# The last attention batch routed ahead of its FFN groups, and the first gathers and the last store's wait moved behind the phase barrier

**Profiler page.** The page is one execution under the profiler, slowest core; times in us unless marked ns, Lnnn a source line. Parts: engine busy times, 40 slices in busy tenths (PEclk is TensorE's granted clock), DMA queues, the critical chain, the costliest instruction groups (busy, mean ns, idle before and its releaser), DMA issues. The chain is left out here.

```text
span 2353.9 us, 39125 instructions
## 1 busy us (share of the span) xinstructions
PE 1996.5 (85%) x11898; PEld 1415.1 (60%) x11899; DVE 1291.5 (55%) x3013; ACT 757.3 (32%) x2192; POOL 868.5 (37%) x840
## 2 busy tenths in 40 slices
PE   1988888895699999569999999999999878878876
PEld 1666666663477777447777777777777643333332
DVE  5888888874244444336666777767666622111221
ACT  2323333322222222155544555554555211111110
POOL 5455665633343343142433333333343231211111
PEclk9998999997799999759999999999999989888898
DMA  6422222231133333422211111112222359999996
GB/s 214 153 84 89 88 73 89 86 120 41 45 100 103 104 97 101 145 71 83 78 64 65 64 65 63 65 64 77 96 82 80 105 188 351 357 356 351 361 358 183
DMA packets 129946, 315.30 MB, mean 134 GB/s; under 512 B 33346, under 2 KB 41538, under 8 KB 121604
## 3 DMA queue, kind: packets, MB, share of 16 engines
q1 hardware_dynamic: 102772, 260.64, 31.6%
q0 software_dynamic: 26880, 52.68, 7.8%
q10 hardware_dynamic: 144, 0.03, 0.0%
HBM read 253.13 MB, written 62.33 MB: 134 GB/s over the span
## 5 line engine op out<-in xcount | busy, mean ns | idle before, releaser
L1566 ACT ACTIVATE attn_pr<-attn_score_ps,attn_nmax 128x128 f32<-128x128 f32 x496 | 201.9, 419 | 198.7 <-DVE attn_nmax L1719 198.7
L1677 POOL DMA_INDIRECT list<-attn_pair,attn_pos x192 | 192.2, 1001 | 72.1 <-issue 61.1
L328 PE MATMUL attn_ffn_ps<-attn_xnT_high,attn_wgu_high 128*128 128x256 f32 x704 | 209.1, 297 | 9.2 <-DVE attn_hT_low L1811 8.2
L328 PE MATMUL attn_ffn_ps<-attn_xnT_low,attn_wgu_high 128*128 128x256 f32 x704 | 200.2, 284 | 0.0
L328 PE MATMUL attn_ffn_ps<-attn_xnT_high,attn_wgu_low 128*128 128x256 f32 x704 | 200.0, 284 | 0.0
L300 POOL TENSOR_SCALAR attn_norm_var_eps<-attn_norm_mean_var 128x2 f32<-128x2 f32 x32 | 7.9, 248 | 469.3 <-DVE attn_norm_mean_var L294 469.2
L1964 POOL DMA_INDIRECT out<-routed_ym,routed_place x32 | 50.2, 1569 | 340.9 <-DVE routed_ym L2127 267.4
L527 PE MATMUL wkv_ffn_ps<-wkv_xnT,wkv_wg 128*128 128x256 f32 x512 | 147.6, 439 | 24.9 <-DVE wkv_x L842 23.8
L1719 DVE TENSOR_REDUCE attn_nmax<-attn_score_ps 128x2 f32<-128x256 f32 x248 | 126.3, 551 | 60.2 <-PE attn_score_ps L1408 59.3
L1011 POOL DMA_INDIRECT y<-routed_ys,first_ffn_pair x72 | 74.0, 1028 | 230.3 <-DVE routed_ys L1161 230.3
L328 PE MATMUL routed_gu_ps<-routed_wgu_high,routed_xT_high 128*128 x288 | 126.0, 438 | 36.1 <-POOL first_ffn_wgu_low L968 36.1
(11 more groups left out here) (292 smaller groups left out, 5076.2 us busy)
## 6 DMA issues: line engine op xcount, KB each, us to landing
second_ffn_room<-in_w_gu SPq DMA_DIRECT2D x32, 1408.0 KB, 26.9
routed_wgu_a<-in_w_gu SPq DMA_DIRECT2D x16, 1408.0 KB, 24.4
routed_wgu_b<-in_w_gu SPq DMA_DIRECT2D x16, 1408.0 KB, 27.5
wkv_x<-in_x SPq DMA_DIRECT2D x32, 512.0 KB, 4.1
second_ffn_room<-y SPq DMA_DIRECT2D x32, 512.0 KB, 5.4
second_ffn_room<-in_w_down SPq DMA_DIRECT2D x32, 512.0 KB, 24.4
wkv_vT<-in_ctxT SPq DMA_DIRECT2D x16, 512.0 KB, 4.2
xn<-wkv_xn SPq DMA_DIRECT2D x16, 512.0 KB, 2.8
```

What stands on the lines that cost most here:

```text
L328: ins = nc.tensor.matmul(out, a[i], b[j], start=start and n == 0, stop=stop and n == 2)
L1566: nc.scalar.activation(pr[u % 2][:, a, j:2 * j + 1, :].rearrange("p k t -> p (k t)"), score_ps[:, a, KEYS[j]], ACT.Exp, bias=nmax[u % 2][: ...
L1677: nc.gpsimd.indirect_dma_start(io["list1"], bass.IndirectOffsetOnAxis(ap=pos[b.s][:, j, k:k + 1], axis=0), pair[b.s][:, j, k, :], None, bo ...
```

**Old kernel.**

- median of 3 runs: 2361.2 us (2356.06 to 2362.68)
- profiled execution, its own time: 2355.61 us
- its span: 2353.9 us
- mean granted TensorE clock: 0.931 of full
- TensorE busy: 1996.5 us (85%)
- VectorE / ScalarE / GpSimd busy: 1291.5 / 757.3 / 868.5 us
- DMA, whole span: 315.30 MB, mean 134 GB/s
- DMA, the last seven of 40 slices: 351 to 361 GB/s, the last slice 183

**Task.**

```python
# second layer, cut to what matters
x3      = x2 + tanh(g_xattn[1]) * attention(q=norm(x2), k=ctx, v=ctx)   # causal, 16 heads
xn      = layernorm(x3)
scores  = softmax(xn @ gate_w.T)                 # 64 experts
w, e    = top_k(scores, 6)
slot    = rank of the (token, expert) pair in its expert, valid if < 64    # per batch of one call, capacity
buf[e, slot] = xn[token]
y       = (silu(buf @ w_gate) * (buf @ w_up)) @ w_down                      # per expert, 352 wide
shared  = (silu(xn @ sw_gate) * (xn @ sw_up)) @ sw_down                     # 704 wide, every token
out     = x3 + tanh(g_ffn[1]) * (sum_k w_k * y[e_k, slot_k] + shared)
```

**Change tried.** In the last batch alone, TensorE now does `logits_back` straight behind `logits` (before: `gate_up` 0 between them), and `ranks` behind two groups of `gate_up` instead of three; VectorE does `slots` behind `hidden` 0 instead of behind `hidden` 0 and 1. The three first gathers, with the wait for the pair list, move from the end of the attention phase to the start of the routed phase. The sync engine no longer waits for the last stores into `out` before the barrier; GpSimd waits for them before its first add into `out`. The semaphores of these stores live longer, and the tiles `x3` are allocated at a higher place, so that nothing of the routed phase lies over them.

```diff
@@ attention_phase
-        x3 = [m.sb(f"x3_{s}", [P, TJ, C]) for s in range(2)]
...
         norm1, norm2 = Norm(m, c, "norm1"), Norm(m, c, "norm2")
+        x3 = [m.sb(f"x3_{s}", [P, TJ, C]) for s in range(2)]
...
-        x3_out = [m.sem(f"x3_out{s}") for s in range(2)]
+        x3_out = c.late.x3_out
@@ sync
                 store_x3(LAST)
                 for s in range(2):
                     sp.wait_ge(xn_out[s], 16 * (B // 2))
-                    sp.wait_ge(x3_out[s], 16 * (B // 2))
@@ tensor
-                    if u == (3 if b.last else 4):
+                    if u == 4:
                         ranks(b)
...
                 ffn_inputs(LAST)
-                for u in range(UNITS):
-                    behind(LAST, u)
+                logits(LAST)
+                logits_back(LAST)
+                for n in range(2):
+                    gate_up(LAST, n)
+                ranks(LAST)
+                for n in range(2, M1):
+                    gate_up(LAST, n)
                 for j in range(TJ):
                     down(LAST, j)
@@ gpsimd
-                for s in range(2):
-                    pool.wait_ge(xn_out[s], 16 * (B // 2))
-                pool.wait_ge(c.late.pairs_in, 16)
-                for i in range(AHEAD1):
-                    c.late.gather(nc, io, i)
@@ vector
                 choose(LAST)
-                for n in range(2):
-                    hidden(LAST, n)
+                hidden(LAST, 0)
                 slots(LAST)
-                for n in range(2, M1):
+                for n in range(1, M1):
                     hidden(LAST, n)
@@ routed1_phase, gpsimd
                 def add(q):
                     pool.wait_ge(ym_s, q.i + 1)
                     alone(pool)
-                    if not q.first:
+                    if q.first:
+                        for s in range(2):
+                            pool.wait_ge(c.late.x3_out[s], 16 * (B // 2))
+                            alone(pool)
+                    else:
                         pool.wait_ge(added[q.before().s % SLOTS1], 16 * uses(q.before()))
                         alone(pool)
...
+                pool.wait_ge(c.late.pairs_in, 16)
+                for i in range(AHEAD1):
+                    c.late.gather(nc, io, i)
                 unrolled(pool, PAIRS1, turn, WAYS1)
@@ Late
+        self.x3_out = [m.sem(f"x3_out{s}") for s in range(2)]
```

**Outcome.** The kernel now needs 0.76% less time.

The kernel with the change takes 2341.97 us (median of 4 runs, 2336.28 to 2346.76) against 2360.21 us before; the ratio is 0.9924 with a 95% interval of 0.9897 to 0.995, so 12 to 24 us less. Twelve later runs of the same kernel had a median of 2350.8 us against 2359.33 us, a ratio of 0.9959 (0.9941 to 0.9978); see the experiments. The ratios are worked out from the single executions and need not be the quotients of the medians. The profiled execution took 2346.76 us, the slowest of the first four, and the one of before 2355.61 us, less than each of its four timed ones (2356.06 to 2362.68); so the two traces are 8.9 us apart and not 18, and are best compared stage by stage.

What follows compares the result with a forecast made beforehand. Bound by the expert-weight stream behind the barrier, so its opening counts: last store near 1898 us, barrier free to close there instead of at 1906.2, 8 to 9 us gained, late gathers costing nothing. Forecast 2352.7 us, 8.5 less, range 2347 to 2359.

Steps and rivals of the forecast that it cites:

- The step that failed: At the barrier ahead of the routed phase: opening 8.2 us behind whatever ends last, taken as a fixed cost.
- the first term: At the barrier: opening 8.2 us behind the last store's issue instead of 11.5, worth 3.3 us.
- A third term: Behind the barrier: the late gathers delay TensorE and the release of slot 0, but cost nothing.
- the earlier end of the shared FFN: Ahead of the barrier: earlier logits and ranks close most engine waits, 5 us; last store issued near 1898 us.
- The scatters stay off the path: Ahead of the barrier: list positions come about 6 us earlier, so the scatters do not hold it.
- The part on the gathers' late start: Behind the barrier: TensorE waits about 1 us of issue and 4.1 to 9.1 us of landing; queued loads bridge it.
- a delay up to 12 us costs nothing: Behind the barrier: loads of pairs 2 and 3 fill queues about 23 us; slot 0 was free at about 10 us.
- The feared 27 us of landing: Behind the barrier: the gathers' small packets queue behind the load burst and land only after some 27 us.
- the way to a kernel of 2369 us: Behind the barrier: late-landing gathers let the weight stream run dry for 15 us, about 2369 us; chance of slower 0.05.

**Why the prediction was right in direction and too small in size.**

**The main cause of the gain is that the barrier between the attention and the routed phase opens 12.4 us earlier, because GpSimd's drain at the end of the block no longer stands behind three late gathers.** From the issue of the last store but one to the first weight load behind the barrier the kernel took 54.2 us before and 41.7 and 41.8 us after, in two traces; this length is called the stretch below. Behind the barrier the stream of expert weights fills the DMA engines, and it moves ahead with the barrier. In the times the change is worth 9.7 us (5.2 to 13.9) by the larger of the two comparisons, with twelve executions, and 18 by the first, with four.

The step that failed: the prediction saw the barrier open 8.2 us behind the end of the third gather, took these 8.2 us as a fixed cost of the barrier, and let them stand behind the last store once the gathers were gone. They were a cost of the gather. In four traces with the gathers ahead of the barrier the first weight load came 8.2 to 8.3 us behind the third of them; in the four with the gathers behind it, it came 1.6 to 5.2 us behind the issue of the last store. Of the 8.2 us before, 7.2 are the drain of GpSimd behind the third gather (done at 1906.2 us, drain over at 1913.4 us), and only 1.0 is the barrier itself. With the change the first weight load comes 1.6 us behind the issue of the last store.

In the prediction's own sum, 8.3 us = 3.3 + 5: the opening was to come 8.2 us behind the last store's issue and not 11.5, and the shared FFN was to end 5 us earlier. Between the first two traces the first term was 9.9 us (11.5 to 1.6) and the second 2.6 (42.7 to 40.1 us between the issues of the last two stores), together 12.4. A third term, what the late gathers cost behind the barrier, was put at nothing; those two traces show 5.5 us there (439.5 against 445.0). That the forecast of 8.5 us lies so near the 9.7 of the twelve executions is therefore luck: one term too small, one too large, one left out.

How the holder was overlooked: the last busy instruction of GpSimd was taken for its end, and the row that names the holder is that of the drain at the block's end. The drain is not just the landing of the data: after the change ScalarE's wait for the scatters is over by 1891.2 us, when it issues the load of the list, and GpSimd's drain goes on until 1896.9 us. Before, the DMA engines move nothing from 1909 us on, and the drain lasts until 1913.4 us. The Trainium skill, page "Perfetto Trace Analysis", section "DMA Instruction — SWDGE (GPSIMD)", says that such an instruction ends in the profile when its descriptors have been written, not when the data have moved. By this the 1906.2 us are no sign that GpSimd was free; the trace agrees: the DMA engines still moved 260 GB/s from 1906 to 1908 us, when the last store had already landed.

The parts, each by a kernel that has only that part, and the stretch it gave; the stretches tell the parts apart, the times do not, since their intervals are 4 to 6 us wide to either side:

- the new order alone: 47.3 us, ratio 0.9963 (8.7 us less). With the routing of the last batch done ahead of most of its FFN, it moves the list positions 6.9 us earlier, and with them scatters, gathers and drain.
- the gathers behind the barrier alone: 47.7 us, ratio 0.9967. It takes the three gathers and their wait for the list out of the way of the drain; the drain behind the last scatter and the store's landing then end within about 1 us of each other.
- the store's wait moved alone: 55.2 us, ratio 1.0002. Worth nothing while the drain ends last. Once order and gathers are changed it is worth 44.0 - 41.7 = 2.3 us of the stretch.
- the whole without the gathers' part: 47.3 us, so the gathers' part is worth 5.5 us of the stretch when the other two are there.

The prediction gave the earlier end of the shared FFN 5 us and let it carry the sum. Between the issues of the last two stores lie 42.6 to 44.2 us in three traces with the old order and 38.6 to 40.1 us in five with the new: means of 43.2 and 39.6, so 3.6 us, not 5 (single pairs of traces differ by 2.4 to 5.6 us). TensorE's waits for VectorE fell from 4.22 + 2.16 to 1.31 + 1.80 us, half of what they were. "The scatters stay off the path" was right with the change, by 2 us: the drain behind them is over at 1896.9 us, the sync engine at the block's end at 1899.0 us. But the 6 to 7 us by which the positions come earlier were counted as slack, while in the kernel before that chain, through scatters, list and gathers to the drain, was the path.

The part on the gathers' late start was that TensorE starts later, that the loads already queued bridge the gap, and that a delay up to 12 us costs nothing. The first two hold in the traces; the third is not shown. TensorE's first transposes come 0.2 us behind the barrier before and 9.2 us behind it after, the first load that needs a slot freed by TensorE is issued 19.8 us behind the barrier instead of 10.5, and the stream does not run dry. Stretches of the first 40 us behind the barrier and of the 340 us after them (us, busy time by engine, granted clock, DMA share, GB/s), before:

```profile
1914.38:1954.38 40.00, 38.93 (x211) 17.97 (x213) 8.63 (x30) 7.35 (x13) 8.00 (x7) 0.90 1.00 353
1954.38:2294.38 340.00, 277.06 (x1375) 123.19 (x1371) 67.78 (x204) 42.07 (x77) 63.05 (x49) 0.89 1.03 356
```

and after:

```profile
1900.01:1940.01 40.00, 29.95 (x160) 13.95 (x162) 6.41 (x25) 6.25 (x11) 8.34 (x8) 0.79 1.00 366
1940.01:2280.01 340.00, 282.60 (x1416) 125.62 (x1414) 68.92 (x205) 41.92 (x77) 65.60 (x51) 0.90 1.03 355
```

TensorE does 9 us less in the first 40 us, the DMA engines are as full (share 1.00) and move more (366 against 353 GB/s). The feared 27 us of landing did not come about: the first six gathers landed in 8.3 to 10.0 us in the midst of the stream, the slowest of the whole trace in 12.3, and the way to a kernel of 2369 us had no part. (Its own terms, 2352.7 + 15 us, make 2367.7.)

As to the size of the measured time: even with all of the 12.4 us kept, 2360.2 us become 2347.8, inside the predicted range of 2347 to 2359. The median of the first four executions, 2342.0 us, is lower still, and that rest has no cause in any trace. The same kernel executed twelve more times gave 2350.8 us, against its kernel before 9.7 us less by the ratio and 8.5 by the medians. I take the rest for the scatter of executions; that is inferred from the repetition, not shown. The two ratios' intervals overlap (0.9897 to 0.995 and 0.9941 to 0.9978), but a difference between the two occasions is not excluded.

One thing stays open, what the late gathers cost behind the barrier. In four traces with the gathers ahead of the barrier the time from its opening to the end of the span is 438.2 to 441.5 us (mean 439.6), in four with the gathers behind it 437.7 to 449.4 us (mean 444.2). If these 4.6 us are real, the later gathers give back most of the 5.5 us that they win at the barrier, and the equal ratios of the whole change (0.9959) and of the change without the gathers' part (0.996) fit that. Half of them can be accounted for: the three gathers now move their rows while the DMA engines are the limit. From the barrier to the end, before and after:

```profile
1914.38:2353.90 439.52, 354.37 (x1760) 157.38 (x1760) 86.26 (x259) 54.06 (x97) 78.77 (x61) 0.88 0.97 332
```
```profile
1900.01:2345.00 444.99, 353.44 (x1760) 156.64 (x1760) 86.19 (x259) 53.97 (x97) 81.67 (x64) 0.88 0.97 330
```

TensorE has the same 1760 matmuls, GpSimd 64 instructions instead of 61, and length times rate gives 146.8 MB against 145.9. This 0.9 MB (the same between the means of four and four traces) is worth some 2.5 us at 355 GB/s, an estimate. The prediction left it out. For the other half no cause was found. But both intervals of the ratios are 4 to 6 us wide to either side, one of the four traces (the gathers' part alone, 437.7 us) shows no loss at all, and in all eight the DMA engines are full for the 380 us behind the barrier. So whether the whole change beats the one without the gathers' part was not settled.

**What to carry to other kernels.**

Ask of a barrier which engine arrives last by the row of its block-end drain, not by its last busy instruction; an engine whose last instruction issues an indirect DMA can be several us from done, here 7. Keep indirect DMAs of GpSimd away from the last stretch ahead of a barrier: move them behind it, or get them issued earlier, and look whether one of the two is enough: here each alone gave 6.5 to 6.9 of the 12.4 us of the stretch and, within the noise, the same time as both. Work moved behind a barrier is not free if the engines there are the limit. A wait is worth removing only once it is the one that ends last: here the store's wait was worth 0 alone and 2.3 us of the stretch with the others gone.

**What the runs showed of the hardware.**

- GpSimd's drain at the end of this block ended 6.9 to 7.3 us behind the end of its last indirect DMA instruction, after gathers (four traces, 7.2 to 7.3 us) as after scatters (four traces, 6.9 to 7.0 us), while the drains of ScalarE, VectorE and the sync engine took 0.15, 0.8 and 0.007 us. For the last 4 us of it before (1909 to 1913.4 us), and of it after (1893 to 1896.9 us), the DMA engines moved nothing.
- The six gathers issued in the first 13 us behind the barrier, together with a burst of weight loads, landed in 8.3 to 10.0 us (after); before, where the first three were issued with no weight load in flight, the shortest landing was 4.1 us.
- One and the same kernel spread over 17 us from execution to execution (23 of the kernel before: 2349.76 to 2366.8 us), with the DMA engines at a share of 1.03 in every trace of the routed phase. Medians of the kernel after from 4 and from 12 executions lay 8.8 us apart.
